# Window attention: the scores as two 128 by 128 blocks and a 64 by 64 corner, the probabilities parted in three copies

## The chip, the cores and the metric

The kernel runs on one core of one Trainium2 chip. TensorE (PE) multiplies matrices into the eight banks of PSUM, VectorE (DVE), ScalarE (ACT) and GpSimd (POOL) work on elements, SyncE (SP) issues most DMAs. Each engine takes its instructions in the order in which they are written, and engines wait for each other on semaphores. The metric is the device time of one execution in microseconds; the median of several executions counts.

## What is computed

The input is 16 sequences of 256 tokens with 256 features. Each token is layer-normalised. An attention branch and a mixture-of-experts branch both start from the normalised rows, and the result is the input plus the attention output times the SiLU of the expert output:

```python
xn = _layernorm(x)
s = attention(xn, w_qkv, w_o)          # 16 heads of 128, rotary, window of 64
g = _silu(ffn(xn, router_w, ...))      # 16 experts, 2 per token, and a shared one
x = x + s * g
...
valid = (j > i - WINDOW) & (j <= i)    # WINDOW = 64
scores = jnp.where(valid, einsum(q, k) * scale, -inf)
out = einsum(softmax(scores), v)
```

A query of a sequence of 256 thus sees at most 64 keys: itself and the 63 before it. Queries 0 to 127 need keys 0 to 127 alone. Queries 128 to 255 need keys 65 to 255: the keys 128 to 255 for all of them, and keys 65 to 127 for the first 63 of them.

## The kernel before

The work has four stages. The first normalises the tokens, transposes them and computes the router and the shared expert; the second builds the table that sorts tokens by expert; the third runs the experts over 80 tiles of 128 tokens (L1236 to L1271); the fourth is the attention, with the gating and the sum behind it. It takes about four fifths of the time, and the change lies in it.

The attention goes over eight groups of two sequences (`NG`). A group has 32 units (`U`): 16 heads by the two sequences. The order of every engine's work is written out by hand; there is no planner. In unit u TensorE issues in this order:

- `scores` of the next unit (L1290 to L1295): two f32 products into bank 2. The first has queries 0 to 127 by keys 0 to 127 (128 columns), the second queries 128 to 255 by keys 64 to 255 (192 columns). The rotated queries are the stationary side.
- three transposes of the unit's probabilities into bank 3 (L1348), each 128 by 128. The tile `p` is 384 columns wide: columns 0 to 127 the first block, columns 128 to 191 zeros (set once, `d_init`), columns 192 to 383 the second block. So keys 64 to 127 of the late queries stand in the lower partitions, under zeros.
- `project_out` of the unit before (L1110, a helper that makes one product of three in float32r parts, so that most products have this line): six products of 256 columns
- half of the projection of a query or key two heads ahead (three products of 512 columns)
- the two products with the values (L1369 and L1370), which read `pT`, the copy of bank 3: 192 columns and 128 columns, overlapping in columns 128 to 191 of bank 4
- the other half of the projection, and half of a value projection (three products each)

ScalarE, in its order per unit: the copy of bank 3 to `pT` (L745, 128 by 384), the exponentials of the next unit (L718, two, with a sum over each row), the copy of bank 4 to `ao` (L749), the two copies that swap the halves of a projection for the rotary (L708, L709), in odd units the copy of the projected values (L713). In units 9 and 11 (`SPLIT_UNITS`) `group_hi` (L679) rounds the next group's tokens behind that, and in the first group `weights_hi` (L702) rounds slices of weights in the units of `V_OUT_UNIT`. In units 27 and 28 of most groups the gate's tanh (L762) comes last.

VectorE, per unit: `masked_max` of the next unit (L1016: scale, mask and row maximum of each block in one instruction), the cosine product (L1008), `normalise` (L1022 the reciprocals, L1025 the scaling of each block), `ao`'s low part (L1066), and now and then gating work. GpSimd does the rotary's sine product and sum (L497, L502).

The copy to `pT` waits for the transposes (`d_t`); the products with the values wait for the copy (`d_te`); between the two TensorE has `project_out` and the half projection to do.

Of the kernel before, what the change touches and what calls it, by code (L numbers as in the profile page):

```python
# [30 lines left out]
P = 128  # L31
D = 256
DC = D // P
SEQ = 256
# [6 lines left out]
HD = 128  # L41
# [5 lines left out]
SCALE = HD ** -0.5  # L47
# [17 lines left out]
V_OUT = [("wv", 0), ("wo", 0), ("wo", 1), ("wv", 1), ("wv", 2), ("wo", 2), ("wo", 3)]  # L65
V_OUT_STAGE = [0, 1, 2, 3, 2, 3, 2]
V_OUT_FIRST = 2
V_OUT_UNIT = [0, 1, 3, 4, 6]
SPLIT_UNITS = (9, 11)
W_ALL = QKV_PIECES + len(V_OUT)  # L70
QUARTER = 2 * NT // 4
LAST = NG - 2
# [9 lines left out]

KEEP = {}
at = 0
for _n, _w in (("ident", P), ("cos", SEQ), ("sin", SEQ), ("mask", 320)):
    KEEP[_n] = (at, at + _w)
    at += _w
KEEP_W = at
ROUTE = {}
at = 0  # L90
# [30 lines left out]
def build(nc, x, consts_keep, consts_route, small, we, wqkv, wv, wo, out):  # L121
# [6 lines left out]
    m = {}  # L128
    s = {}
    with ctx:  # L130
        def sb(scope, name, shape, dt=F32):
            t = scope.enter_context(nc.sbuf_tensor(name, shape, dt))
            m[name] = t
            return t
# [104 lines left out]
        with ExitStack() as d:  # L239
            m["rot"] = [sb(d, f"rot{i}", [P, GT]) for i in range(2)]  # L240
            m["qcos"] = [sb(d, f"qcos{i}", [P, GT]) for i in range(2)]
            m["qk"] = [[sb(d, f"qk{i}{k}", [P, GT]) for k in range(2)] for i in range(2)]
            m["p"] = [sb(d, f"p{i}", [P, 384]) for i in range(2)]
            m["pT"] = [sb(d, f"pT{i}", [P, 384]) for i in range(2)]
            m["ao"] = [sb(d, f"ao{i}", [P, 2, SEQ], F32R) for i in range(2)]
            m["nmax"] = [sb(d, f"nmax{i}", [P, 2]) for i in range(2)]
            m["psum_"] = [sb(d, f"psum_{i}", [P, 2]) for i in range(2)]
            m["rsum"] = [sb(d, f"rsum{i}", [P, 2]) for i in range(2)]
            sb(d, "pos_cur", [P, 2, GJ], I32)

        bank = [ctx.enter_context(nc.psum_tensor(f"bank{i}", [P, 512], F32)) for i in range(8)]
# [278 lines left out]
        def _(act):  # L530
# [183 lines left out]

            def exps(g, par):
                act.wait_ge(s["d_max"], g + 1)
                for k, cols in enumerate((slice(0, 128), slice(192, 384))):
                    last = nc.scalar.activation(m["p"][par][:, cols], m["p"][par][:, cols], ACT.Exp, bias=m["nmax"][par][:, k:k + 1],  # L718
                                                scale=-1.0, accum_out=m["psum_"][par][:, k:k + 1])
                last.then_inc(s["d_exp"], 1)  # L720
# [20 lines left out]
            def group(it, more):  # L741
                for u in range(U):
                    g, h = it * U + u, u // 2
                    act.wait_ge(s["d_t"], g + 1)
                    nc.scalar.copy(m["pT"][u % 2][:, :], bank[3][:, 0:384]).then_inc(s["d_te"], 1)  # L745
                    if more or u + 1 < U:
                        exps(g + 1, (u + 1) % 2)
                    act.wait_ge(s["d_pv"], g + 1)
                    nc.scalar.copy(m["ao"][u % 2][:, 0, :], bank[4][:, 0:SEQ]).then_inc(s["d_ahi"], 1)  # L749
                    if more or u + 4 < U:  # L750
                        swap_halves(g + 4, u % 2)
                    if u % 2 and (more or h + GJ < H):
                        v_out(it * H + GJ + h, (u // 8 + 1) % 2, h % 4)
                    if more and u in SPLIT_UNITS:
                        act.wait_ge(s["xx_in"], 16 * it + 32)
                        group_hi(it + 1, SPLIT_UNITS.index(u))
                    if it == 0 and u in V_OUT_UNIT:
                        weights_hi(V_OUT_FIRST + V_OUT_UNIT.index(u))
                    if u + early(more) in (GATE - 3, GATE - 2):
                        act.wait_ge(s["d_y"], it * 2 * GJ + 2 * GJ)  # L760
                        rows = slice(0, 2) if u + early(more) == GATE - 3 else slice(2, 4)
                        nc.scalar.activation(m["g1"][:, rows, :], m["gate"][:, rows, :], ACT.Tanh, scale=0.5).then_inc(s["d_tanh"], 1)  # L762
# [6 lines left out]
        def _(dve):  # L769
# [126 lines left out]
            c, n, k = m["endsA"], m["endsB"], 1  # L896
            while k < E:
                step(tt(n[:, pad:pad + E], c[:, pad:pad + E], c[:, pad - k:pad - k + E], ALU.add))
                c, n, k = n, c, k * 2
# [110 lines left out]

            def masked_max(g, par):

                dve.wait_ge(s["d_init"], 1)
                wait_apart(dve, s["d_s"], g + 1, s["dve_carrier"])
                for k, (cols, to) in enumerate(((slice(0, 128), slice(0, 128)), (slice(128, 320), slice(192, 384)))):
                    last = nc.vector.tensor_tensor_reduce(out=m["p"][par][:, to], in0=bank[2][:, cols], in1=mask[:, cols], scale=-SCALE,  # L1016
                                                          scalar=3e38, op0=ALU.add, op1=ALU.min, accum_out=m["nmax"][par][:, k:k + 1])
                last.then_inc(s["d_max"], 1)

            def normalise(g, par):  # L1020
                dve.wait_ge(s["d_exp"], g + 1)
                nc.vector.reciprocal(m["rsum"][par][:, :], m["psum_"][par][:, :]).then_inc(s["d_rc"], 1)  # L1022
                dve.wait_ge(s["d_rc"], g + 1)
                for k, cols in enumerate((slice(0, 128), slice(192, 384))):
                    last = ts(m["p"][par][:, cols], m["p"][par][:, cols], m["rsum"][par][:, k:k + 1], None, ALU.mult)  # L1025
                last.then_inc(s["d_pn"], 1)

# [4 lines left out]
            times_cos(2, 0)  # L1032
            weights_lo(0)
            for par in range(2):
                last = nc.vector.memset(m["p"][par][:, 128:192], 0.0)
            last.then_inc(s["d_init"], 1)
            masked_max(0, 0)
            normalise(0, 0)
# [65 lines left out]
        def _(pe):  # L1104
            mm = nc.tensor.matmul
# [182 lines left out]
            def scores(g, par, b):  # L1288

                pe.wait_ge(s["d_rope"], 2 * (g // 2) + 2 if isinstance(g, int) else g + 2 - b)  # L1290
                wait(pe, s["d_max"], g)
                q, k = m["qk"][par]
                at = b * SEQ
                mm(bank[2][:, 0:128], q[:, at:at + 128], k[:, at:at + 128], start=True, stop=True)  # L1294
                mm(bank[2][:, 128:320], q[:, at + 128:at + 256], k[:, at + 64:at + 256], start=True, stop=True).then_inc(s["d_s"], 1)  # L1295

            def project_out(it, u):

# [37 lines left out]
            for n in ("c_hlo", "c_yev"):  # L1336
                pe.wait_ge(s[n], ST)
            pe.wait_ge(s["w_lo"], QKV_PIECES + 1)

            def units(it, first, end, more):  # L1340
                for u in range(first, end):
# [2 lines left out]
                        scores(g + 1, ((u + 1) // 2) % 2, (u + 1) % 2)  # L1344

                    pe.wait_ge(s["d_pn"], g + 1)
                    for k in range(3):
                        last = nc.tensor.transpose(bank[3][:, k * P:(k + 1) * P], m["p"][u % 2][:, k * P:(k + 1) * P], m["ident"])  # L1348
                    last.then_inc(s["d_t"], 1)
                    if it == 0 and u == 1:  # L1350
# [11 lines left out]
                    if ahead:  # L1362
# [3 lines left out]
                    pe.wait_ge(s["d_ve"], it * H + GJ * (u // 8 + 1))  # L1366
                    pe.wait_ge(s["d_te"], g + 1)
                    v, col = m["v"][(u // 8) % 2], (h % 4) * HD
                    mm(bank[4][:, 0:192], v[:, 2 * b, col:col + HD], m["pT"][u % 2][:, 0:192], start=True, stop=False, skip_group_check=True)  # L1369
                    mm(bank[4][:, 128:256], v[:, 2 * b + 1, col:col + HD], m["pT"][u % 2][:, 256:384], start=False, stop=True,  # L1370
                       skip_group_check=True).then_inc(s["d_pv"], 1)
                    if ahead:
                        project(xs, (h + 2) % H, b, 1, False, True).then_inc(s["d_proj"], 1)
# [15 lines left out]
def constants():  # L1389

    f = np.float32
    i = np.arange(P)
    keep = np.zeros((P, KEEP_W), f)
    keep[:, slice(*KEEP["ident"])] = np.eye(P, dtype=f)
    inv = (f(1.0) / f(10000.0) ** (np.arange(0, HD, 2, dtype=f) / f(HD))).astype(f)
    ang = (inv[:, None] * np.arange(SEQ, dtype=f)[None, :]).astype(f)
    keep[:, slice(*KEEP["cos"])] = np.concatenate([np.cos(ang), np.cos(ang)])
    keep[:, slice(*KEEP["sin"])] = np.concatenate([-np.sin(ang), np.sin(ang)])
    q = np.concatenate([np.repeat(i[:, None], 128, 1), np.repeat(128 + i[:, None], 192, 1)], 1)
    k = np.concatenate([np.arange(128), 64 + np.arange(192)])[None, :]  # L1400
    keep[:, slice(*KEEP["mask"])] = np.where((k <= q) & (k > q - WINDOW), 0.0, MASKED)
    route = np.zeros((P, ROUTE_W), f)
    route[:, slice(*ROUTE["tri"])] = i[:, None] < i[None, :]
    route[:, slice(*ROUTE["iota_p"])] = i[None, :]
    route[:, slice(*ROUTE["iota_t"])] = np.arange(ST)[None, :]
    tok = np.arange(NT)[None, :] * P + i[:, None]
    route[:, slice(*ROUTE["tok"])] = np.stack([tok // 64, tok % 64], 2).reshape(P, -1)
    route[:, slice(*ROUTE["tile"])] = (i[:, None] + P * np.arange(TC)[None, :]) // E
    route[:, slice(*ROUTE["expert"])] = i[:, None] % E
    route[:, slice(*ROUTE["slot"])] = i[:, None] * P  # L1410
    route[:, slice(*ROUTE["rev"])] = (E - np.arange(E))[None, :]
    return keep, route
# [34 lines left out]
```

## Time and profile before

| what | us |
|---|---|
| median of 3 runs (lowest to highest) | 1369.36 (1366.87 to 1370.74) |
| the profiled execution | 1371.45 |
| its span, first to last instruction | 1369.5 |
| TensorE busy | 1316.1 (96%) |
| ScalarE, VectorE, GpSimd busy | 996.5, 983.6, 887.3 |

The mean granted TensorE clock of the profiled execution is 0.993 of full speed. In the profile a group of instructions has its line, its engine, what it writes and reads (out<-in), its shape and its count; then its busy time, the mean duration of one, and the idle time of the engine ahead of it. PE is the products, PEld the loads of their stationary side. Products are pipelined, so a duration is from start to the end of its results, longer than the distance from one start to the next; what a product costs a full queue is read from the distances of starts.

### The profile page before, as it was taken

The page shows a single profiled execution, that of the slowest core. Times are in us where ns is not written, and L with a number is a line of the kernel's source. Part 1 is how long each engine was busy: PE and PEld are TensorE (multiplying, and loading weights), DVE is VectorE, ACT ScalarE, POOL GpSimd, SP SyncE. Part 2 cuts the span into 40 slices and gives each one's busy share as a digit, 9 for nine tenths or more (in the row PEclk, how much of TensorE's full clock was granted, in tenths as well). Part 3 has the DMA queues.
Part 4 walks back from the last instruction along what each step waited for, and adds up shares of the span by engine and source line. Part 5 has one row for each costly group of instructions (what it writes and reads, how often), then busy time and mean ns, then how long its engine had stood idle before and what let it go on. Part 6 is the DMA issues. An engine that isn't in the chain of part 4 may idle for free.

```text
span 1369.5 us, 26474 instructions
## 1 busy us (share of the span) xinstructions
PE 1316.1 (96%) x8206; PEld 1166.5 (85%) x8207; DVE 983.6 (72%) x3030; ACT 996.5 (73%) x2697; POOL 887.3 (65%) x743
## 2 busy tenths in 40 slices
PE   3889999999999999999999999999999999999997
PEld 2468899878989898989898989898989898989996
DVE  7788677566677677767776777677767776777676
ACT  4655788787777777777777777777777777777775
POOL 1468766367766766676667666766686668667763
PEclk9899999999999999999999999999999999999999
DMA  9633777821002000100010001000100010001000
GB/s 328 230 102 107 220 220 215 175 97 46 16 1 62 21 12 1 63 20 13 1 62 24 9 1 62 24 9 1 62 24 9 1 63 28 5 5 55 20 1 32
DMA packets 54574, 83.87 MB, mean 61 GB/s; under 512 B 5552, under 2 KB 40496, under 8 KB 54448
## 3 DMA queue, kind: packets, MB, share of 16 engines
q1 hardware_dynamic: 44080, 57.10, 12.9%
q0 software_dynamic: 6912, 18.88, 5.6%
q10 hardware_dynamic: 3456, 6.29, 1.4%
q8 instruction: 68, 1.11, 0.3%
q14 instruction: 58, 0.48, 0.1%
HBM read 55.00 MB, written 27.26 MB: 60 GB/s over the span
## 4 chain that ended last, share of the span: by engine, by line
PE 82%; DVE 8%; DMA 3%; issue 3%; POOL 2%; ACT 2%; POOLq 0%; ACTq 0%; SPq 0%; DVEq 0%
PE bank L1110 54%; PE bank L1369 6%; PE bank L1348 6%; PE bank L1295 6%; PE bank L1370 4%; PE bank L1294 4%; DMA xs<-xn_rows,slot_cur 3%; POOL xs L472 2%; DVE oht L924 1%; DVE ohp L923 1%; DVE stats L778 1%; DVE xT L840 1%; PE bank L1247 0%; DMA xg<-in_x 0%; ACT xn L579 0%
## 5 line engine op out<-in xcount | busy, mean ns | idle before, releaser
L497 POOL TENSOR_TENSOR rot<-rot,keep 128x512 f32<-128x512 f32 x256 | 332.6, 1299 | 317.5 <-ACT rot L709 317.1
L502 POOL TENSOR_TENSOR qk<-qcos,rot 128x512 f32<-128x512 f32 x256 | 328.4, 1283 | 41.1 <-DVE qcos L1008 4.7
L1110 PE MATMUL bank<-xb,wqkv_hi 128*128 128x512 f32 x1024 | 342.9, 416 | 0.0
L1025 DVE TENSOR_SCALAR p<-p,rsum 128x128 f32<-128x128 f32 (+1 forms) x512 | 276.9, 580 | 9.0
L1016 DVE CUSTOM_DVE_ANT_0 p<-bank,keep 128x128 f32<-128x128 f32 (+1 forms) x512 | 146.0, 322 | 161.5 <-PE bank L1295 161.2
L1110 PE MATMUL bank<-wo_hi,ao 128*128 128x256 f32 x1024 | 244.9, 302 | 0.9 <-DVE ao L1066 0.9
L708 ACT COPY rot<-bank 64x512 f32<-64x512 f32 x256 | 149.1, 582 | 97.6 <-PE bank L1110 96.8
L718 ACT ACTIVATE p<-p,nmax 128x128 f32<-128x128 f32 (+1 forms) x512 | 216.2, 427 | 0.7 <-DVE nmax L1016 0.4
L1110 PE MATMUL bank<-xb,wqkv_lo 128*128 128x512 f32 x512 | 201.2, 393 | 0.0
L749 ACT CAST ao<-bank 128x256 fp32r<-128x256 f32 x256 | 95.2, 372 | 126.8 <-PE bank L1370 122.3
L1008 DVE TENSOR_TENSOR qcos<-bank,keep 128x512 f32<-128x512 f32 x256 | 175.7, 686 | 4.6 <-ACT rot L709 4.2
L1110 PEld LDWEIGHTS bank<-wo_hi,ao 128*128 128x128 f32 x1024 | 175.5, 189 | 1.2 <-DVE ao L1066 1.1
L1110 PEld LDWEIGHTS bank<-xb,wqkv_hi 128*128 128x128 f32 x1024 | 157.2, 191 | 0.5
L745 ACT COPY pT<-bank 128x384 f32<-128x384 f32 x256 | 123.0, 481 | 44.7 <-PE bank L1348 43.0
L1110 PE MATMUL bank<-wv_hi,xb 128*128 128x512 f32 x384 | 151.6, 395 | 0.0
L709 ACT COPY rot<-bank 64x512 f32<-64x512 f32 x256 | 147.7, 577 | 2.9
L1110 PE MATMUL bank<-wo_lo,ao 128*128 128x256 f32 x512 | 143.9, 281 | 0.0
L1022 DVE RECIPROCAL rsum<-psum 128x2 f32<-128x2 f32 x256 | 42.5, 166 | 138.4 <-ACT p L718 138.4
L1369 PE MATMUL bank<-pT,v 128*128 128x192 f32 x512 | 127.4, 330 | 1.8 <-ACT pT L745 1.6
L1348 PE MATMUL bank<-keep,p 128*128 128x128 f32 x768 | 125.9, 273 | 1.3 <-DVE p L1025 1.3
L1295 PE MATMUL bank<-qk 128*128 128x192 f32 x512 | 125.7, 327 | 0.0
L1369 PEld LDWEIGHTS bank<-pT,v 128*128 128x128 f32 x512 | 93.8, 188 | 31.5 <-issue 12.1
(168 smaller groups left out, 2784.2 us busy)
## 6 DMA issues: line engine op xcount, KB each, us to landing
slot_rows<-yc SPq DMA_DIRECT2D x80, 128.0 KB
ffn_stage<-in_we ACTq DMA_DIRECT2D x24, 256.0 KB, 3.5
qkv_stage<-in_wqkv SPq DMA_DIRECT2D x18, 256.0 KB
xg<-in_x SPq DMA_DIRECT2D x8, 512.0 KB, 8.4
xn_rows<-xn SPq DMA_DIRECT2D x8, 512.0 KB, 5.4
xT_groups<-xT_raw SPq DMA_DIRECT2D x8, 512.0 KB, 4.1
shared_rows<-ysh SPq DMA_DIRECT2D x8, 512.0 KB, 4.2
xb_raw<-xT_groups SPq DMA_DIRECT2D x8, 512.0 KB, 5.8
```

What stands on the lines that cost most here:

```text
L497: nc.gpsimd.tensor_tensor(rot, rot, sin, ALU.mult).then_inc(s["d_sin"], 1)
L502: nc.gpsimd.tensor_tensor(m["qk"][head_par][par][:, :], m["qcos"][par][:, :], m["rot"][par][:, :], ALU.add).then_inc(s["d_rope"], 1)
L708: nc.scalar.copy(m["rot"][b][0:64, :], bank[b][64:128, :])
L709: nc.scalar.copy(m["rot"][b][64:128, :], bank[b][0:64, :]).then_inc(s["d_qs"], 1)
L718: last = nc.scalar.activation(m["p"][par][:, cols], m["p"][par][:, cols], ACT.Exp, bias=m["nmax"][par][:, k:k + 1], scale=-1.0, accum_out= ...
L1008: tt(m["qcos"][par][:, :].rearrange("p (b n) -> p b n", b=2), bank[par][:, :].rearrange("p (b n) -> p b n", b=2), cos, ALU.mult).then_inc( ...
L1016: last = nc.vector.tensor_tensor_reduce(out=m["p"][par][:, to], in0=bank[2][:, cols], in1=mask[:, cols], scale=-SCALE, scalar=3e38, op0=AL ...
L1025: last = ts(m["p"][par][:, cols], m["p"][par][:, cols], m["rsum"][par][:, k:k + 1], None, ALU.mult)
L1110: last = mm(dst, w[a], v[b], start=start and i == 0, stop=stop and i == 2, skip_group_check=shared_bank)
L1295: mm(bank[2][:, 128:320], q[:, at + 128:at + 256], k[:, at + 64:at + 256], start=True, stop=True).then_inc(s["d_s"], 1)
L1348: last = nc.tensor.transpose(bank[3][:, k * P:(k + 1) * P], m["p"][u % 2][:, k * P:(k + 1) * P], m["ident"])
L1369: mm(bank[4][:, 0:192], v[:, 2 * b, col:col + HD], m["pT"][u % 2][:, 0:192], start=True, stop=False, skip_group_check=True)
```

## The change

The scores become three products: queries 0 to 127 by keys 0 to 127, queries 128 to 255 by keys 128 to 255, and queries 128 to 191 by keys 64 to 127, the corner of 64 by 64. The corner is written over partitions 0 to 63 and columns 192 to 255 of bank 2: these queries (128 to 191) don't see the keys 192 to 255 that stood there. The mask is set to match. So maximum, exponential and normalising have two blocks of 128 columns, `p` is 256 columns wide, and two transposes put it into bank 3.

`pT` becomes 320 columns in five blocks of 64. Three ScalarE copies part bank 3: columns 0 to 127 as they are; of columns 128 to 255, the lower 64 partitions to blocks 3 and 4; the upper 64 partitions to blocks 2 and 4. The upper half of block 3 and the lower half of block 2 are zeros, set once. The products with the values have 192 and 128 columns as before. TensorE waits for the zeros (`d_init`) once, ahead of the units, where VectorE's `masked_max` waited in each. The weight slice of unit 1 and the token splits of units 9 and 11 move to units 2, 10 and 12.

```diff
-V_OUT_UNIT = [0, 1, 3, 4, 6]
-SPLIT_UNITS = (9, 11)
+V_OUT_UNIT = [0, 2, 3, 4, 6]
+SPLIT_UNITS = (10, 12)
+QB = 64
...
-            m["p"] = [sb(d, f"p{i}", [P, 384]) for i in range(2)]
-            m["pT"] = [sb(d, f"pT{i}", [P, 384]) for i in range(2)]
+            m["p"] = [sb(d, f"p{i}", [P, 2 * P]) for i in range(2)]
+            m["pT"] = [sb(d, f"pT{i}", [P, 5 * QB]) for i in range(2)]
...
 def exps(g, par):
-                for k, cols in enumerate((slice(0, 128), slice(192, 384))):
+                for k, cols in enumerate((slice(0, P), slice(P, 2 * P))):
...
 def group(it, more):    # ScalarE
-                    nc.scalar.copy(m["pT"][u % 2][:, :], bank[3][:, 0:384]).then_inc(s["d_te"], 1)
+                    pT = m["pT"][u % 2]
+                    nc.scalar.copy(pT[:, 0:2 * QB], bank[3][:, 0:2 * QB])
+                    nc.scalar.copy(pT[0:QB, 3 * QB:5 * QB], bank[3][0:QB, 2 * QB:4 * QB])
+                    nc.scalar.copy(pT[QB:P, :].rearrange("p (b n) -> p b n", n=QB)[:, 2:5:2, :],
+                                   bank[3][QB:P, 2 * QB:4 * QB].rearrange("p (b n) -> p b n", n=QB)).then_inc(s["d_te"], 1)
...
 def masked_max(g, par):
-                dve.wait_ge(s["d_init"], 1)
-                for k, (cols, to) in enumerate(((slice(0, 128), slice(0, 128)), (slice(128, 320), slice(192, 384)))):
+                for k, cols in enumerate((slice(0, P), slice(P, 2 * P))):
...
             for par in range(2):
-                last = nc.vector.memset(m["p"][par][:, 128:192], 0.0)
+                nc.vector.memset(m["pT"][par][QB:P, 3 * QB:4 * QB], 0.0)
+                last = nc.vector.memset(m["pT"][par][0:QB, 2 * QB:3 * QB], 0.0)
...
 def scores(g, par, b):
-                mm(bank[2][:, 0:128], q[:, at:at + 128], k[:, at:at + 128], start=True, stop=True)
-                mm(bank[2][:, 128:320], q[:, at + 128:at + 256], k[:, at + 64:at + 256], start=True, stop=True).then_inc(s["d_s"], 1)
+                mm(bank[2][:, 0:P], q[:, at:at + P], k[:, at:at + P], start=True, stop=True)
+                mm(bank[2][:, P:2 * P], q[:, at + P:at + 2 * P], k[:, at + P:at + 2 * P], start=True, stop=True)
+                mm(bank[2][0:QB, 3 * QB:4 * QB], q[:, at + P:at + P + QB], k[:, at + QB:at + P], start=True, stop=True).then_inc(s["d_s"], 1)
...
+            pe.wait_ge(s["d_init"], 1)
 def units(it, first, end, more):
-                    for k in range(3):
+                    for k in range(2):
                         last = nc.tensor.transpose(bank[3][:, k * P:(k + 1) * P], m["p"][u % 2][:, k * P:(k + 1) * P], m["ident"])
...
-                    mm(bank[4][:, 0:192], v[:, 2 * b, col:col + HD], m["pT"][u % 2][:, 0:192], start=True, stop=False, skip_group_check=True)
-                    mm(bank[4][:, 128:256], v[:, 2 * b + 1, col:col + HD], m["pT"][u % 2][:, 256:384], start=False, stop=True,
+                    pT = m["pT"][u % 2]
+                    mm(bank[4][:, 0:3 * QB], v[:, 2 * b, col:col + HD], pT[:, 0:3 * QB], start=True, stop=False, skip_group_check=True)
+                    mm(bank[4][:, 2 * QB:4 * QB], v[:, 2 * b + 1, col:col + HD], pT[:, 3 * QB:5 * QB], start=False, stop=True,
                        skip_group_check=True).then_inc(s["d_pv"], 1)
```

## Rows read from the trace of the kernel before

**Rows 1.** The page: busy time by engine, and the chain that ended last.

```profile
PE 1316.1 (96%) x8206; PEld 1166.5 (85%) x8207; DVE 983.6 (72%) x3030; ACT 996.5 (73%) x2697; POOL 887.3 (65%) x743
...
PE 82%; DVE 8%; DMA 3%; issue 3%; POOL 2%; ACT 2%; POOLq 0%; ACTq 0%; SPq 0%; DVEq 0%
```

**Rows 2.** Windows, the attention: us, busy PE, PEld, DVE, ACT, POOL; PEclk, DMA share, GB/s.

```profile
278.00:1358.00 1080.00, 1075.43 (x6590) 961.94 (x6589) 771.47 (x2421) 806.35 (x2196) 723.35 (x581) 1.00 0.08 25
```

**Rows 3.** The chain in one unit: start us, us, what.

```profile
802.10 0.22 PE bank L1294 x2
802.32 0.33 PE bank L1295 x2
802.65 0.33 PE bank L1348 x3
```

**Rows 4.** Timeline of PE (start us, us, instruction) where the array's width changes.

```profile
26.05 0.21 PE L1137 MATMUL bank<-keep,lgT 16*128 16x16 f32 x1
26.19 0.33 PE L1121 MATMUL bank<-keep,xn 128*128 128x128 f32 x1
...
27.01 0.27 PE L1121 MATMUL bank<-keep,xn 128*128 128x128 f32 x1
27.21 0.60 PE L1128 MATMUL bank<-xT_raw,small_raw 128*16 128x512 f32 x1
...
28.51 0.59 PE L1128 MATMUL bank<-xT_raw,small_raw 128*16 128x512 f32 x1
...
29.04 0.42 PE L1137 MATMUL bank<-keep,lgT 16*128 16x16 f32 x4
...
136.30 0.27 PE L1226 MATMUL bank<-keep,eid 128*1 128x128 f32 x1
136.50 0.39 PE L1110 MATMUL bank<-small_hi,hT 128*128 128x256 f32 x1
...
136.73 0.28 PE L1110 MATMUL bank<-small_lo,hT 128*128 128x256 f32 x1
```

**Rows 5.** Groups of instructions by shape, ScalarE's reads of banks.

```profile
L676 ACT CAST hcT<-bank 128x128 fp32r<-128x128 f32 x80 | 21.9, 274 | 0.0
...
L745 ACT COPY pT<-bank 128x384 f32<-128x384 f32 x228 | 109.6, 481 | 38.8 <-PE bank L1348 38.7
...
L749 ACT CAST ao<-bank 128x256 fp32r<-128x256 f32 x227 | 84.4, 372 | 114.0 <-PE bank L1370 110.8
```

**Rows 6.** Timeline of two units: behind a value copy, and without one.

```profile
802.49 0.49 PE L1348 MATMUL bank<-keep,p 128*128 128x128 f32 x3
802.70 0.59 ACT L713 COPY v<-bank 128x512 f32<-128x512 f32 x1
803.18 0.49 ACT L745 COPY pT<-bank 128x384 f32<-128x384 f32 x1
804.00 0.41 PEld L1369 LDWEIGHTS bank<-pT,v 128*128 128x128 f32 x2
804.85 1.08 DVE L1025 TENSOR_SCALAR p<-p,rsum 128x128 f32<-128x128 f32 x2
...
806.71 0.49 PE L1348 MATMUL bank<-keep,p 128*128 128x128 f32 x3
...
807.23 0.48 ACT L745 COPY pT<-bank 128x384 f32<-128x384 f32 x1 [0.34 <-PE bank L1348]
...
808.22 0.41 PEld L1369 LDWEIGHTS bank<-pT,v 128*128 128x128 f32 x2
```

**Rows 7.** Timeline of PEld and ACT around a unit behind a token split.

```profile
598.22 0.42 PEld L1294 LDWEIGHTS bank<-qk 128*128 128x128 f32 x2
...
600.21 0.48 ACT L745 COPY pT<-bank 128x384 f32<-128x384 f32 x1
...
600.80 0.30 PEld L1369 LDWEIGHTS bank<-pT,v 128*128 128x128 f32 x2 [0.35 <-issue]
602.62 0.42 PEld L1294 LDWEIGHTS bank<-qk 128*128 128x128 f32 x2
```

More of the change, by code:

```diff
@@ L84 @@
 at = 0
-for _n, _w in (("ident", P), ("cos", SEQ), ("sin", SEQ), ("mask", 320)):
+for _n, _w in (("ident", P), ("cos", SEQ), ("sin", SEQ), ("mask", 2 * P)):
     KEEP[_n] = (at, at + _w)
@@ L1011, in masked_max @@
             def masked_max(g, par):
-                dve.wait_ge(s["d_init"], 1)
                 wait_apart(dve, s["d_s"], g + 1, s["dve_carrier"])
-                for k, (cols, to) in enumerate(((slice(0, 128), slice(0, 128)), (slice(128, 320), slice(192, 384)))):
-                    last = nc.vector.tensor_tensor_reduce(out=m["p"][par][:, to], in0=bank[2][:, cols], in1=mask[:, cols], scale=-SCALE,
+                for k, cols in enumerate((slice(0, P), slice(P, 2 * P))):
+                    last = nc.vector.tensor_tensor_reduce(out=m["p"][par][:, cols], in0=bank[2][:, cols], in1=mask[:, cols], scale=-SCALE,
                                                           scalar=3e38, op0=ALU.add, op1=ALU.min, accum_out=m["nmax"][par][:, k:k + 1])
@@ L1023, in normalise @@
                 dve.wait_ge(s["d_rc"], g + 1)
-                for k, cols in enumerate((slice(0, 128), slice(192, 384))):
+                for k, cols in enumerate((slice(0, P), slice(P, 2 * P))):
                     last = ts(m["p"][par][:, cols], m["p"][par][:, cols], m["rsum"][par][:, k:k + 1], None, ALU.mult)
@@ L1398, in constants @@
     keep[:, slice(*KEEP["sin"])] = np.concatenate([-np.sin(ang), np.sin(ang)])
-    q = np.concatenate([np.repeat(i[:, None], 128, 1), np.repeat(128 + i[:, None], 192, 1)], 1)
-    k = np.concatenate([np.arange(128), 64 + np.arange(192)])[None, :]
+    q = np.concatenate([np.repeat(i[:, None], P, 1), np.repeat(P + i[:, None], P, 1)], 1)
+    k = np.tile(np.arange(2 * P)[None, :], (P, 1))
+    k[0:QB, 3 * QB:4 * QB] = np.arange(QB, 2 * QB)
     keep[:, slice(*KEEP["mask"])] = np.where((k <= q) & (k > q - WINDOW), 0.0, MASKED)
```

## The prediction

> **What bounds the kernel now.** I read the page's busy shares and its chain first [rows 1]: TensorE is busy 96% of the span and 82% of the chain that ended last is TensorE. Then I cut the trace into stages with the view of windows [rows 2]: the attention stage lasts 1080 us from 278 to 1358, and TensorE is busy for 1075.4 of them at a granted clock of 1.00 (2.4 GHz). With 256 units in the stage that is 4.22 us a unit. ScalarE has 806 us of work there, 3.15 us a unit, VectorE 771, GpSimd 723. So a unit costs what TensorE's instructions cost one behind the other, and the other engines count only where TensorE comes to wait for them. The chain inside one unit shows the price of each instruction by its place in that queue [rows 3]: two passes of the 128-column scores (L1294) 0.22 us, two of the 192-column scores (L1295) 0.33, three transposes (L1348) 0.33, so 0.11 a transpose. An f32 product shows as two passes; a pass costs 0.11 at 128 columns and 0.165 at 192, so its columns set it (0.00086 us a column).
>
> **TensorE, what goes.** The second scores block shrinks from 192 to 128 columns: 0.33 - 0.22 = 0.11 us less. One transpose of three goes: 0.11 us less. The two products with the values keep their widths (192 and 128 columns), so they keep their price. Together 0.22 us a unit.
>
> **TensorE, what comes.** A corner product of 64 by 64 whose stationary side has 64 columns, two passes of 64 moving columns. By columns a pass costs 0.055, two 0.11. If that were all, the unit would be 0.11 us shorter. But it stands between two full-width products, and the trace shows what a change of width costs [rows 4]. The records name the array's rows and columns in use (128\*128, 128\*16, 16\*128, 128\*1), and where that pair changes TensorE loses time twice:
> - The next product starts late. The last full transpose (L1121) starts at 27.01 and the 128\*16 product (L1128) at 27.21: 0.20 instead of 0.11, 0.09 lost. L1128 to L1137 (128\*16 to 16\*128): 28.51 to 29.04, 0.53 for a pass of 512 columns that by its columns takes 0.44, 0.09 lost. Back to full width, L1226 to L1110: 136.30 to 136.50, 0.20 instead of 0.11, 0.09. L1137 to L1121: 26.05 to 26.19, 0.14 where four in a row are 0.07 apart ((0.42 - 0.21) / 3), 0.07.
> - The first product behind the change holds its own weight load, which in a steady stream hides behind the product ahead: the first L1110 is 0.39 long against 0.28 for the next (0.11), the first transpose 0.33 against 0.27 (0.06), the first 16-column L1128 0.60 against 0.59 (0.01).
>
> The Trainium skill, "TensorEngine Tiling (Array Packing)", Key Properties, says that a change of tiling mode, not only of the tile, drains TensorE, and lists 128 by 64 as a mode of its own. By that rule the corner drains the array on its way in and on its way out; without it the unit would come out 0.11 us shorter. The rows above agree with the rule for widths 16 and 1; no row has a width of 64.
>
> I take it that 64 columns count as a change, as 16 and 1 do. No row has a load of 64 weight columns, so it is bounded by 0.01 (16 columns) and 0.11 (128); on a straight line between them it is 0.05. ("TensorE: Matmul & The Clock Gate", LDWEIGHTS, of the Trainium skill gives columns / 1.2 ns, an estimate of 0.053 us for 64, which would leave the sum as it is.) The sum of a unit, in us: entry 0.095, corner load 0.05, two passes 0.11, exit 0.095, the exposed load of the first transpose behind it 0.06, together 0.41. Less the 0.22 that goes: **+0.19 us a unit, 256 units, +48.6 us.** Nothing hides it, since TensorE has no idle time in a unit.
>
> Bounds of these terms: low, 0.07 at each change, load 0.01, transpose load 0.06 and passes 0.11: 0.32 - 0.22 = 0.10, +26 us. High, load 0.11 and each pass at 0.07 (the pace of L1137, whose products are shorter than their loads): 0.095 + 0.11 + 0.14 + 0.095 + 0.06 = 0.50, less 0.22 is 0.28, +72 us. Below nothing only in the first rival.
>
> **ScalarE: one copy becomes three.** The old copy of 384 columns takes 0.481 us; a 128-column read of a bank by ScalarE takes 0.274 (L676) [rows 5]. Halving partitions need not shorten it, so I take 0.274 for each. Neighbours can overlap: the value copy starts at 802.70, is 0.59 long, and the old pT copy starts at 803.18, 0.11 before its end [rows 6]. Three copies thus take from 3 x 0.274 - 2 x 0.11 = 0.60 to 0.86 with gaps of 0.02, an extra 0.12 to 0.38. Does the value product wait? Its load (L1369) follows the copy by 0.11 where it really waits: the copy ends at 600.69, the load is at 600.80 [rows 7]. In units with a value copy ahead the old copy ends at 803.67 and the load starts at 804.00: 0.22 to spare. In the others the copy ends at 807.71 and the load is at 808.22: 0.40 to spare [rows 6]. The added 0.19 of TensorE lies ahead of the copy's release and of the product alike, so it takes nothing from the second kind, and gives the first about 0.15 more (there the transposes end at 802.98, and ScalarE is free to take the copy only at 803.18). 0.37 and 0.40 against at most 0.38: hidden, 0 us. If the cover were gone, 0.1 us over is 26 us.
>
> Behind the copies the exponentials start 0.1 to 0.3 later, while each second one is 64 columns shorter. They feed VectorE's normalising, which ends at 805.93 against transposes at 806.71 [rows 6]: 0.78 to spare, plus the 0.19. Hidden. VectorE's shorter maximum and normalising save time on an engine with 309 us idle in the stage; 0 us. The dropped d_init wait was long satisfied, the one on TensorE stands once ahead of the units, the two extra memsets run once: 0.
>
> **The moved weight and token splits.** group_hi moves from units 9 and 11, which have a value copy, to 10 and 12, which have none. Today the unit behind it is longer: 598.22 to 602.62 is 4.40 us instead of 4.22 [rows 7], twice in each of 7 groups, 14 x 0.18 = 2.5 us. After the move ScalarE does the same cast without the 0.48 us of a value copy ahead of it, so I count **-2.5 us** (at worst -1, since the longer pT copies eat part). One weight slice moves from unit 1 to 2 in the first group, its DMA wait with it: under 0.6 us, taken as 0. Copies in the last units, where nothing covers them, some +0.5 us: within rounding.
>
> Sum: +48.6 - 2.5 = +46.1. The profiled execution took 1371.45 us (span 1369.5, 1.95 around it), which gives 1417.5; the median shown, 1369.36, is 2.1 lower, so I forecast **1416 us**.
>
> **Rivals.**
> - **The corner is no change of width** (64 columns run like 128). Then TensorE gives back 0.11 a unit, -28 us, and -2.5 of the splits. But the load of L1369 comes 0.11 earlier while in the 124 units behind a value copy (16 in each of seven groups, 12 in the last) ScalarE is no earlier: 0.11 to spare against an extra of 0.12 to 0.38, a wait of 0.01 to 0.27, +1 to +33 us. Between 1340 and 1372, in the middle (extra 0.25, wait 0.14, +17) 1356: faster. For it: no row shows 64. Against: every change of width that the trace has costs 0.07 to 0.09 before the next start.
> - **Drain without exposed loads** (the weights come in during the drain): 0.095 + 0.11 + 0.095 - 0.22 = +0.08, +20.5 - 2.5, which is 1387. Against it: 0.39 against 0.28 on the first product behind a change.
> - **The copies outlast their cover as well.** If each took the 0.37 of a 256-column read of a bank (L749) [rows 5], three take 1.1, an extra 0.63: waits of 0.26 in 124 units and 0.23 in the other 132, +62 on top of the forecast, 1478; at half of that 1447. It decides from 0.38 us extra on. Against it: 0.274 is measured for this width.
>
> **How the numbers follow.** Forecast 0.78, no change of width 0.08, drain alone 0.09, copies on top 0.05. The forecast's own range is 1402 to 1432 (load of the corner between its bounds, changes at 0.07 to 0.1). The range for 8 in 10 takes in the drain alone at the low end and part of the last rival at the top: 1384 to 1436. About 0.3% (4 us) is what can be told from no change: faster than that 0.06 (most of the first rival), within it 0.02, slower 0.92.
>
> **What would show it.** In the changed trace: the corner starting 0.20 behind the last pass of the second block; the first transpose 0.15 behind the corner's last pass and 0.33 long; records 128\*64; a unit of 4.41 us instead of 4.22; no unit of 4.59 behind group_hi; L1369's load with no more idle time than now, its gap behind the last copy over 0.11; the granted clock still 1.00. A unit of about 4.11 with 128\*64 records in an even stream would prove the forecast wrong, and so would a load of L1369 that follows the last copy by 0.11 in every unit.

## The result and the profile after

The changed kernel takes 1415.75 us (median of 4 executions, 1413.26 to 1418.91) against 1370.05 us for the kernel before (4 executions). The ratio is 1.0334, 95% interval 1.0307 to 1.0361: 3.3% slower, 45.7 us. The forecast was 1416.

The page of the changed kernel: its span, busy time by engine, and the chain by engine.

```profile
span 1413.7 us, 27246 instructions
...
PE 1359.6 (96%) x8463; PEld 1172.8 (83%) x8463; DVE 867.3 (61%) x3032; ACT 1062.7 (75%) x3209; POOL 885.8 (63%) x743
...
PE 81%; DVE 7%; POOL 3%; issue 3%; DMA 3%; ACT 2%; POOLq 0%; ACTq 0%; SPq 0%; DVEq 0%
```

The shares are those of [rows 1]: TensorE 96% busy, 81% of the chain. A reader who looks at shares alone sees no change, though TensorE's busy time grew by 43.5 us, while by its columns each unit asks for 0.11 us less. The window of the attention answers to [rows 2] (columns as there):

```profile
278.00:1402.00 1124.00, 1120.12 (x6846) 969.57 (x6844) 656.41 (x2422) 872.03 (x2704) 720.51 (x581) 1.00 0.08 24
```

The stage is 44 us longer at the same granted clock of 1.00. VectorE has 115 us less to do and ScalarE 66 more, and neither moved the end: the stage is still TensorE's queue. The chain of one unit, beside [rows 3] (start us, us, what):

```profile
800.57 0.22 PE bank L1299 x2
800.79 0.22 PE bank L1300 x2
801.01 0.26 PE bank L1301 x2
801.27 0.37 PE bank L1355 x2
```

L1299 and L1300 are the two blocks, L1301 the corner, L1355 the two transposes. Before, the same steps took 0.22 + 0.33 + 0.33 = 0.88; now 0.22 + 0.22 + 0.26 + 0.37 = 1.07, that is +0.19. The corner costs 0.26 for two passes of 64 columns, and two transposes cost more than three did. The timeline of PE shows why (start us, us, instruction):

```profile
800.62 0.39 PE L1300 MATMUL bank<-qk 128*128 128x128 f32 x2
800.94 0.33 PE L1301 MATMUL bank<-qk 128*64 128x64 f32 x2
801.20 0.33 PE L1355 MATMUL bank<-keep,p 128*128 128x128 f32 x1
```

The records are now marked 128\*64. The second pass of L1300 starts at 800.73 (two passes of 0.275 in 0.39, so 0.11 after the first) and the corner at 800.94: 0.21 later instead of 0.11. The corner's last pass starts at 801.05 (0.33 - 0.22 behind 800.94) and the transposes at 801.20: 0.15 instead of 0.055. The first transpose is 0.33 long, where one in a steady stream had 0.27 [rows 4]. These are the signatures that [rows 4] has at every change of width.

### The profile page after: what moved, and what is told of

Read it like the earlier page. It is cut to its first block, busy times and chain, and to the rows that moved or that the text cites. A ratio compares the mean times of both kernels' runs of the same rounds, so it can differ in the third digit from the quotient of the medians.

```text
span 1413.7 us, 27246 instructions
## 1 busy us (share of the span) xinstructions
PE 1359.6 (96%) x8463; PEld 1172.8 (83%) x8463; DVE 867.3 (61%) x3032; ACT 1062.7 (75%) x3209; POOL 885.8 (63%) x743
## 4 chain that ended last, share of the span: by engine, by line
PE 81%; DVE 7%; POOL 3%; issue 3%; DMA 3%; ACT 2%; POOLq 0%; ACTq 0%; SPq 0%; DVEq 0%
PE bank L1115 51%; PE bank L1355 7%; PE bank L1377 6%; PE bank L1301 5%; PE bank L1300 4%; PE bank L1299 4%; PE bank L1378 4%; POOL xs L473 3%; DMA xs<-xn_rows,slot_cur 2%; DVE oht L929 1%; DVE ohp L928 1%; DVE xT L845 1%; DVE stats L783 1%; DMA xg<-in_x 0%; ACT xn L580 0%
## 5 line engine op out<-in xcount | busy, mean ns | idle before, releaser
L1020 DVE CUSTOM_DVE_ANT_0 p<-bank,keep 128x128 f32<-128x128 f32 x512 | 128.4, 289 | 223.5 <-PE bank L1301 223.5
L719 ACT ACTIVATE p<-p,nmax 128x128 f32<-128x128 f32 x512 | 201.5, 394 | 6.5
L1029 DVE TENSOR_SCALAR p<-p,rsum 128x128 f32<-128x128 f32 x512 | 180.5, 392 | 9.0
L1299 PEld LDWEIGHTS bank<-qk 128*128 128x128 f32 x512 | 95.9, 188 | 23.8 <-POOL qk L503 2.2
L1115 PEld LDWEIGHTS bank<-xb,wqkv_lo 128*128 128x128 f32 x512 | 96.2, 188 | 22.8
L1355 PE MATMUL bank<-keep,p 128*128 128x128 f32 x512 | 112.2, 301 | 0.8 <-DVE p L1029 0.7
```

The lines of the kernel that those rows point to most:

```text
L1020: last = nc.vector.tensor_tensor_reduce(out=m["p"][par][:, cols], in0=bank[2][:, cols], in1=mask[:, cols], scale=-SCALE, scalar=3e38, op0= ...
L1115: last = mm(dst, w[a], v[b], start=start and i == 0, stop=stop and i == 2, skip_group_check=shared_bank)
L1299: mm(bank[2][:, 0:P], q[:, at:at + P], k[:, at:at + P], start=True, stop=True)
```

## The experiments

Every ratio below is against executions of the kernel before that were taken together with the kernel named; what one experiment gains or loses against another is read from their ratios.

### Is the price paid on entering and leaving, or for each narrow product?

In the kernel two_corners the corner is computed twice. In no_corner it isn't computed, and the signal moves to the second block's product; the result then lacks keys 64 to 127 for the queries 128 to 191.

```diff
 scores, two_corners
+                for half in range(2):
-                mm(bank[2][0:QB, 3 * QB:4 * QB], ...).then_inc(s["d_s"], 1)
+                    last = mm(bank[2][0:QB, (3 + half) * QB:(4 + half) * QB], ...)
...
 scores, no_corner
-                mm(bank[2][0:QB, 3 * QB:4 * QB], ...).then_inc(s["d_s"], 1)
```

> The changed kernel with the corner product computed twice, one behind the other, the first into columns 192 to 255 and the second into columns 256 to 319, which nobody reads. Theory (the drain is paid on entering and leaving the narrow width, whatever is inside): 2 x 0.055 us more a unit, 256 units, +28, about 1444 us (1440 to 1450). Rival A (every narrow product pays a drain or an exposed load of its own): another 0.2 to 0.4 us a unit, +51 to +105, 1467 to 1521. Rival B (TensorE is not what sets the unit): less than +10.

Measured: 1443.43 us (two executions), 1.0537 times the kernel before (1.0481 to 1.0592). Against the changed kernel's 1.0334 that is 0.0203, or 28 us, as the theory has it. The chain of one unit of two_corners:

```profile
801.61 0.38 PE bank L1302 x4
801.98 0.37 PE bank L1357 x2
```

Four narrow passes take 0.38 instead of 0.26, and the transposes behind them 0.37 as before. A second narrow product costs 0.12 us, about its columns (0.11); the 0.2 us of changing width are paid once.

> The changed kernel without the corner product, so that keys 64 to 127 are left out for the queries 128 to 191; two full-width scores products and two transposes remain. Theory: the whole price of the corner goes, 0.095 + 0.05 + 0.11 + 0.095 + 0.055 = 0.41 us a unit, 4.00 us, -105; but TensorE then reaches the value products 0.2 us before the copies are done in the 124 units behind a value copy, +25; about 1337 us (1318 to 1345). Rival A (a product of 64 columns costs its 0.11 us and the rest of the loss is elsewhere): -28, 1388. Rival B (the copies set the unit everywhere): no change, 1410 to 1416.

Measured: 1337.32 us (two executions), ratio 0.9762 (0.971 to 0.9814). The chain of one unit of no_corner, and the timeline of its weight loads:

```profile
780.07 0.22 PE bank L1299 x2
780.29 0.22 PE bank L1300 x2
780.51 0.22 PE bank L1354 x2
```

```profile
779.68 0.42 PEld L1299 LDWEIGHTS bank<-qk 128*128 128x128 f32 x2
...
783.78 0.42 PEld L1299 LDWEIGHTS bank<-qk 128*128 128x128 f32 x2
...
787.79 0.42 PEld L1299 LDWEIGHTS bank<-qk 128*128 128x128 f32 x2
```

Without the narrow product the same two transposes take 0.22 instead of 0.37. A unit takes 4.01 us where nothing waits, 0.40 less than 4.41: the corner's whole price, 0.41 in the forecast. Every second unit takes 4.10, since the copies are then late for the value products. The total agrees with the theory, its parts less well: I had priced that wait at 0.20 us. The load is indeed 0.20 late (2.05 behind the unit's first scores product, against 1.85 in the units that don't wait), but the unit loses only 0.09 (the part on why the prediction was right has the reason). In return some 9 us of the gain do not come in units that waited for other engines already: the first nine, the last ones, and those behind a split or a tanh.

### Is it the width or the third product?

In the kernel wide the corner keeps its place and its 64 moving columns, but its stationary side has 128 columns. VectorE's maximum picks the pieces.

```diff
-                mm(bank[2][0:QB, 3 * QB:4 * QB], q[:, at + P:at + P + QB], k[:, at + QB:at + P], ...)
+                mm(bank[2][:, 2 * P:2 * P + QB], q[:, at + P:at + 2 * P], k[:, at + QB:at + P], ...)
...
 masked_max: three instructions, the second block's as
+                out p[QB:P, P:2 * P], from bank[2][QB:P, P:2 * P]
+                out p[0:QB, P:2 * P], from columns P:P + QB and 2 * P:2 * P + QB of bank[2][0:QB]
```

> The corner product keeps its place, its 64 moving columns and its two passes, but its stationary side is the full 128 queries; it goes to columns 256 to 319 of bank 2, and VectorE's maximum reads the second block in two instructions of 64 partitions (one of them from two pieces), so the result is complete. Theory (the change of width costs, not the product): the corner follows the second block 0.11 us later instead of 0.205, the transposes follow it 0.055 later instead of 0.152, none starts with an exposed load; 0.30 us less a unit, 4.11 instead of 4.407. Then the value products come up to 0.11 us too early for the copies in the 124 units behind a value copy: some 0.10 us of wait each, +12. Together about 1416 - 76 + 13 = 1353 us, between 1340 and 1362. Rival A (a third scores product costs 0.3 us whatever its width): a unit stays at 4.4, 1414 to 1418. Rival B (the three copies set the unit): VectorE's extra instruction comes on top, 1416 or more.

Measured: 1362.06 us, ratio 0.9924 (0.9895 to 0.9953). TensorE has the same number of products and of moving columns, only the width differs (VectorE has an instruction more), and 4.1 points, 56 us, are gone: rivals A and B fall. But it is 9 us over the 1353 that I expected. The chain of one unit of wide, and its weight loads:

```profile
782.32 0.22 PE bank L1305 x2
782.54 0.17 PE bank L1306 x2
782.71 0.23 PE bank L1360 x2
```

```profile
782.27 0.30 PEld L1306 LDWEIGHTS bank<-qk 128*128 128x128 f32 x2
782.44 0.26 PEld L1360 LDWEIGHTS bank<-keep,p 128*128 128x128 f32 x2
```

No 0.21, no 0.15, no long first transpose. But the two corner passes take 0.17, not the 0.11 of their columns. I read the reason from the loads: the second load of L1306 starts 0.11 behind the first (782.27 and 782.38), the transposes' load at 782.44, and the transposes start 0.11 behind that. Passes of 0.055 are too short to cover loads of 0.11. That is 0.06 us a unit, 15 us, more than the miss; the waits for the copies, which I had priced at 12 us, cost nearly nothing in return. The kernel packed_psum, below, has no such short pass, and its unit is 0.07 us shorter than that of wide (4.12 and 4.19), which fits the reading.

> As the kernel with the wide corner, and ScalarE's copy of the projected values moves, in three of four cases, from ahead of the probability copies to behind the exponentials of the next unit. Theory: the waits of 0.10 us behind value copies go in three of four units of this kind, 124 to 32: 9 us less than the wide corner alone, about 1344 us (1338 to 1350). Rival (what is left over is TensorE's own time, the copies are covered in either order): the same as the wide corner alone, within 2 us. Rival (the value copy in its new place makes the copy of the attention output late): slower than the wide corner alone.

```diff
 group, ScalarE, behind exps(g + 1, ...)
+                    if u and u % 2 == 0 and u % 8 and (more or h - 1 + GJ < H):
+                        v_out(it * H + GJ + h - 1, ((u - 1) // 8 + 1) % 2, (h - 1) % 4)
...
-                    if u % 2 and (more or h + GJ < H):
+                    if u % 8 == 7 and (more or h + GJ < H):
```

Measured: 1361.33 us, 0.9923 (0.9898 to 0.9948), the same as wide. The first rival was right and the theory wrong: there were no 9 us of waits to remove.

### What did the three copies cost?

> The changed kernel with one copy of 256 columns in place of three, so the parting is left out: the probabilities of the second block are used as if all its keys were 128 to 255. Theory (the three copies are covered by TensorE's work): only the seven units behind the tanh, the first group and the last units gain, 1 to 3 us less than the changed kernel. Rival (the copies carry a part of the loss): 0.2 us in the 124 units behind a value copy or in all, 25 to 50 us less.

```diff
-                    nc.scalar.copy(pT[:, 0:2 * QB], ...) and two more
+                    nc.scalar.copy(pT[:, 0:4 * QB], bank[3][:, 0:4 * QB]).then_inc(s["d_te"], 1)
```

Measured: 1415.45 us, 1.0317 (1.0289 to 1.0345), within the interval of the changed kernel. The copies are covered, and the second rival falls. The trace of one_copy has the gain behind the tanh: seven units of 4.60 us became 4.42. But its ordinary unit takes 4.42 instead of 4.41, which takes the gain back; the added time lies in `project_out` and the projections, and its cause stays open. In the changed kernel's timeline the last of the three ends at 802.37 and the load that waits for them starts at 802.66:

```profile
801.68 0.27 ACT L747 COPY pT<-bank 128x128 f32<-128x128 f32 x1 [0.54 <-PE bank L1355]
801.84 0.26 ACT L748 COPY pT<-bank 64x128 f32<-64x128 f32 x1
802.11 0.26 ACT L749 COPY pT<-bank 64x128 f32<-64x128 f32 x1
...
802.66 0.41 PEld L1377 LDWEIGHTS bank<-pT,v 128*128 128x128 f32 x2
...
806.51 0.26 ACT L749 COPY pT<-bank 64x128 f32<-64x128 f32 x1
...
807.07 0.41 PEld L1377 LDWEIGHTS bank<-pT,v 128*128 128x128 f32 x2
```

That is 0.29 us, of which 0.11 is the way of the signal [rows 7], and 0.30 in the unit behind a value copy. Three copies take 0.69 us (801.68 to 802.37), between my bounds of 0.60 and 0.86.

> The kernel before with its copy of bank 3 in three (256 columns over all partitions, then 128 columns over the lower and over the upper 64), nothing else. By the changed kernel's trace the copies take some 0.27 + 0.27 + 0.26 = 0.80 us instead of 0.48, 0.32 more. Theory: the old queue of TensorE has 0.22 us to spare behind a value copy and 0.39 elsewhere, so 0.10 us of wait in 124 units, +12, and the full 0.32 in 21 units that wait already, +7: about 19 us slower than the kernel before (12 to 24). Rival (ScalarE has idle time enough in every unit): no difference.

```diff
-                    nc.scalar.copy(m["pT"][u % 2][:, :], bank[3][:, 0:384]).then_inc(s["d_te"], 1)
+                    for rows, cols in ((slice(0, P), slice(0, 256)), (slice(0, 64), slice(256, 384)), (slice(64, P), slice(256, 384))):
+                        last = nc.scalar.copy(m["pT"][u % 2][rows, cols], bank[3][rows, cols])
+                    last.then_inc(s["d_te"], 1)
```

Measured: 1383.07 us, 1.0097 (1.0075 to 1.0118): +13 us, at the low end of what I expected. The loads of one split unit:

```profile
598.34 0.42 PEld L1296 LDWEIGHTS bank<-qk 128*128 128x128 f32 x2
...
601.24 0.30 PEld L1371 LDWEIGHTS bank<-pT,v 128*128 128x128 f32 x2 [0.66 <-issue]
603.06 0.42 PEld L1296 LDWEIGHTS bank<-qk 128*128 128x128 f32 x2
```

The split unit grew from 4.40 [rows 7] to 4.72, by the whole 0.32 of the longer copies; 21 such units (twice a split and once a tanh in seven groups) make 6.7 us, the +7 of the theory. Its +12 did not come: the other 97 units behind a value copy, the first nine and the last units aside, keep 4.22 to 4.24 us, though their loads come 0.10 late. The span of this profile is only 7.1 us over that of the kernel before, but that fits the 6.7 by luck: the attention began 3.8 us earlier in this execution. From the first scores product of the first unit to that of the last it took 1089.2 us, against 1079.2 before. Of these 10.0 us the 21 units have 6.6, the first nine units (the weight slices) 1.9, the last units 1.0 and all the others 0.6.

### The moved units

> The changed kernel with the weight slices and token splits back in their old units (0, 1, 3, 4, 6 and 9, 11). Theory: the value products behind a value copy have 0.18 us to spare in the changed kernel's trace (load 0.29 behind the last copy, 0.11 where it waits), and a cast of 0.53 put ahead of the copies makes them wait 0.35, twice in seven groups: +4.9, and the slice in unit 1 up to 0.6 more: about 5 us slower than the changed kernel. Rival (TensorE's longer unit hides the casts in either place): no difference, under 1 us.

```diff
-V_OUT_UNIT = [0, 2, 3, 4, 6]
-SPLIT_UNITS = (10, 12)
+V_OUT_UNIT = [0, 1, 3, 4, 6]
+SPLIT_UNITS = (9, 11)
```

Measured: 1421.27 us, 1.0380 (1.0353 to 1.0406), some 6 us over the changed kernel, with intervals that overlap. The trace is sharper (timeline of loads, a unit behind a token split):

```profile
613.23 0.42 PEld L1299 LDWEIGHTS bank<-qk 128*128 128x128 f32 x2
616.02 0.30 PEld L1377 LDWEIGHTS bank<-pT,v 128*128 128x128 f32 x2 [0.35 <-issue]
617.83 0.42 PEld L1299 LDWEIGHTS bank<-qk 128*128 128x128 f32 x2
```

The unit takes 4.60 instead of 4.41. In the changed kernel the unit behind the moved split has none of it:

```profile
614.90 0.42 PEld L1299 LDWEIGHTS bank<-qk 128*128 128x128 f32 x2
...
617.39 0.41 PEld L1377 LDWEIGHTS bank<-pT,v 128*128 128x128 f32 x2
...
619.31 0.42 PEld L1299 LDWEIGHTS bank<-qk 128*128 128x128 f32 x2
```

The load came 0.31 later than without the cast (2.79 behind the unit's first load, against 2.49 by these rounded rows), where 0.35 was expected; the 0.35 in the row is idle time of the loads, not lateness. The unit lost only 0.19. Fourteen such units make 2.7 us, not the 4.9 of the theory. All units together grew by 4.0 us, so some 2 us of the difference of the medians are not in these profiles' units.

> The kernel before with only the moved units (weight slice from unit 1 to 2, token splits from 9 and 11 to 10 and 12). Theory: the 14 units of 4.40 us become 4.22, 2.5 us, and the slice up to 0.6: 2 to 4 us faster than the kernel before. Rival (the delay moves with the cast): no difference, with 14 longer units at other places in the trace.

The diff is that of the change's two constants alone. Measured: 1369.74 us, 0.9983 (0.9968 to 0.9998), so -2.3 us, and a span 2.7 us shorter; the forecast's term was -2.5. The unit behind the moved split takes 4.22, where the one behind the old split took 4.40 [rows 7], so the delay did not move with the cast:

```profile
601.30 0.42 PEld L1294 LDWEIGHTS bank<-qk 128*128 128x128 f32 x2
...
605.52 0.42 PEld L1294 LDWEIGHTS bank<-qk 128*128 128x128 f32 x2
```

### Two transposes without a narrow product

If the narrow product is the whole loss, the other half of the change, two transposes for three, must be worth its 0.11 us when the scores stay at 192 columns and full width. The corner must then be brought into place by another engine.

> No corner product: the second scores product has 192 columns at full width as in the kernel before, and VectorE copies the 64 by 64 corner within the probabilities' tile ahead of the exponentials; two transposes and three copies as in the changed kernel; the copy of projected values stands behind the exponentials as in the kernel wide_later. The result is complete. Theory: a pass shorter than the load behind it is paid at the load's pace, which is what the wide corner lost (its second pass 0.11 us instead of 0.055); with one pass of 0.165 instead of 0.11 and 0.06 to 0.11 a unit takes 4.22 - 0.11 = 4.11 us, 0.06 to 0.07 less than the wide corner: about 1346 us (1340 to 1354). Rival (after the wide corner another engine sets the unit at 4.18): 1358 to 1364.

```diff
-                mm(bank[2][:, P:2 * P], ...) and the corner
+                mm(bank[2][:, P:2 * P + QB], q[:, at + P:at + 2 * P], k[:, at + QB:at + 2 * P], ...)
...
 masked_max, behind the two maxima (p is 320 columns wide)
+                nc.vector.tensor_copy(m["p"][par][0:QB, 2 * P:2 * P + QB], m["p"][par][0:QB, P:P + QB]).then_inc(s["d_max"], 1)
```

Measured: 1405.04 us, 1.0254 (1.0227 to 1.0281), 59 us over the expectation. Neither the theory nor the rival had this. The group, a timeline of one unit, and the two longest waits of it that are new (engine, line, waited for: us in total, times, longest):

```profile
L1027 DVE COPY p<-p 64x64 f32<-64x64 f32 x225 | 194.9, 866 | 0.0
```

```profile
783.44 1.29 POOL L498 TENSOR_TENSOR rot<-rot,keep 128x512 f32<-128x512 f32 x1 [1.12 <-ACT rot L710]
...
783.99 0.79 DVE L1027 COPY p<-p 64x64 f32<-64x64 f32 x1
...
784.81 0.40 ACT L719 ACTIVATE p<-p,nmax 128x128 f32<-128x128 f32 x1 [0.41 <-DVE p L1027]
```

```profile
ACT p L719 <- DVE p L1027: 107.3, 224, 1.5
...
PEld bank L1120 <- ACT v L714: 57.5, 83, 1.4
```

A copy of 64 by 64 elements takes 0.87 us, since it ends only with GpSimd's running instruction: 783.44 + 1.29 = 784.73, the copy ends at 784.78. Of its 256 copies 253 start while a GpSimd instruction runs, and each of them ends 0.04 to 0.06 us behind the end of one; the three that find GpSimd idle take 0.18 us. ScalarE waits for the copy with the exponentials, the copy of projected values behind them is late, and TensorE waits for that.

> As the kernel packed, but VectorE brings the corner into its place by a third masked maximum of 64 by 64 that reads bank 2, in place of the copy within the tile, and the copy of projected values stays where the changed kernel has it. The result is complete. Theory (the copy within SBUF waited for GpSimd's running instruction, some 0.8 us in place of 0.1 to 0.2, and held up the exponentials; one that reads PSUM doesn't wait): the corner's step takes 0.2 to 0.4 us, no unit stands at 4.5, and TensorE sets the unit at 4.11 us plus the 0.02 that the wide corner waits: about 1348 us (1341 to 1356). Rival (VectorE's third instruction alone, whatever it reads, makes the exponentials and the values late): 1380 or more.

```diff
-                nc.vector.tensor_copy(m["p"][par][0:QB, 2 * P:2 * P + QB], m["p"][par][0:QB, P:P + QB]).then_inc(s["d_max"], 1)
+                nc.vector.tensor_tensor_reduce(out=m["p"][par][0:QB, 2 * P:2 * P + QB], in0=bank[2][0:QB, P:P + QB], in1=mask[0:QB, P:P + QB], ...,
+                                               accum_out=m["unread"][0:QB, :]).then_inc(s["d_max"], 1)
```

Measured: 1348.16 us, 0.9837 (0.9813 to 0.986): 1.6% faster than the kernel before, 68 us faster than the changed one, and the 1348 of the theory. The same step now (group), and the unit's length (timeline of PE):

```profile
L1027 DVE CUSTOM_DVE_ANT_0 p<-bank,keep 64x64 f32<-64x64 f32 x225 | 47.5, 211 | 0.0
```

```profile
782.39 0.39 PE L1305 MATMUL bank<-qk 128*128 128x128 f32 x2
...
786.51 0.38 PE L1305 MATMUL bank<-qk 128*128 128x128 f32 x2
```

0.21 us for the corner's step and 4.12 us for a unit, 0.10 under the kernel before: the saved transpose, nearly whole.

> The same with the copy of projected values behind the exponentials, as in the kernel packed. Theory: a late load costs TensorE some 0.12 us less than its lateness, so the waits behind value copies are small and their removal gives 0 to 3 us against packed_psum. Rival (the order of the value copy is what slowed packed): 20 us or more slower than packed_psum.

Measured: 1347.92 us, 0.9823 (0.9797 to 0.9849), the same as packed_psum. The order of the value copy does not matter while the copies are on time, and it was not what slowed packed.

## Why the prediction was right, and which of its steps were off

- **What bounds the kernel**: right. The stage is TensorE's queue before and after, and one_copy shows that ScalarE's three copies take no part in the loss.
- **What goes**: right. 0.33 became 0.22 for the second block; the third transpose was worth 0.10 to 0.11, as packed_psum shows by itself.
- **What comes**: right in size and in its parts. Entry 0.205 instead of 0.11, two passes of 0.11 together with an exposed load of 0.05, exit 0.15 instead of 0.055, the first transpose 0.06 longer. 4.41 was forecast for a unit, and 4.41 is there. That 64 columns count as a change of width, which no row of before showed, holds. two_corners showed that the price is for the change, wide that it is for the width.
- **The units' sum**: 255 distances of 0.187 are 47.7 us, less 2.5 for the splits 45.2; the units together, and the span, grew by 44.2. Of the last microsecond 0.7 lies in the first nine units, where the weight slices are rounded; the moved slice had been put at under 0.6 and taken as 0.
- **ScalarE's copies, 0 us**: right, with 0.18 us to spare. By my own bounds it was not sure: behind a value copy the spare 0.37 stood against an extra of up to 0.38, and I called that hidden. The extra measured 0.21 (0.69 less 0.48).
- **The moved units, -2.5 us**: right (-2.3 in the median, -2.7 in the span).
- **"If the cover were gone, 0.1 us over is 26 us"**: wrong. A late load costs less than its lateness. 0.10 late cost nothing (before_three, behind a value copy), 0.20 late cost 0.09 (no_corner), 0.31 late cost 0.19 (old_units), and in the kernel before the load behind a split is 0.30 late (2.58 behind the unit's first load [rows 7], against 2.29 in the unit behind it) and cost 0.18. The first 0.10 to 0.12 us cost nothing. The rows show why: a load in time runs beside the product ahead and starts 0.22 before its own product (804.00 [rows 6] and 804.22), a late one 0.03 before it (600.80 and 600.83), and then the pair of passes is 0.07 longer. 0.22 - 0.03 - 0.07 is 0.12. From the timelines of the kernel before:

```profile
600.83 0.56 PE L1369 MATMUL bank<-pT,v 128*128 128x192 f32 x2
...
604.91 0.41 PEld L1369 LDWEIGHTS bank<-pT,v 128*128 128x128 f32 x2
...
804.22 0.49 PE L1369 MATMUL bank<-pT,v 128*128 128x192 f32 x2
```

This mis-sized the waits of two rivals (no change of width, copies on top), not the forecast.
- **The bound of 0.07 us for a short pass** came from L1137, whose loads have 16 rows and are a transpose's. Short full-width f32 passes in wide took 0.17 us for two, not 0.11 to 0.14. The rival without a change of width gave 1356 in the middle; wide, the nearest kernel to it, takes 1362.

## What to carry to other kernels

Price a product by its columns only while it has the same array width as its neighbours: here one change to 64 stationary columns and back cost 0.30 us over the product's 0.11 of streaming, together nearly twice the 0.22 that the rest of the change saved, and nothing of it shows in the share of busy time. At equal width a pass must still be long enough for the load behind it: in wide two passes of 64 columns took 0.17 us instead of 0.11. An experiment with the same work at full width takes the two halves of such a change apart: without the narrow product the change (with the corner brought into place by VectorE) is 1.6% faster than the kernel before, with it 3.3% slower. Before a wait gets a price, read how far ahead of its product the operand's load runs: here the first 0.10 to 0.12 us of a late load cost nothing.

## What the runs showed of the hardware that I had not expected

- VectorE's copy within SBUF waited for GpSimd's running instruction: 0.87 us for 64 by 64 elements, against 0.21 for a masked maximum of the same size that reads PSUM. The normalising of the first block had shown the same in the kernel before, without harm: 1.08 us for two instructions [rows 6], the first of them 0.85 us long beside GpSimd, the second 0.31.
- ScalarE's copies overlap by about 0.1 us behind one over 128 partitions (801.68 to 801.84, with 0.27 long) and not behind one over 64 (801.84 to 802.11, with 0.26 long).
